# Layer 0 scores of a head pair: four half-height matmuls, or two full-height ones over a block-diagonal k

## What was changed

q and k of an octet get tiles of their own. k's tile has two blocks; head e of a pair writes its 64 partitions into block e, and GpSimd writes zeros, once, into the other 64 partitions of each block. A matmul over all 128 partitions then gives the scores of both heads side by side. For the first 128 queries only the first 128 keys are computed (2 x 128 columns), for the second 128 queries all keys (2 x 256). PSUM is indexed by query block instead of by head.

```diff
-        qkT = sb("qkT", [P, 2, 2, PAIRS, S], F32R)
+        qT = sb("qT", [P, 2, PAIRS, S], F32R)
+        kT = sb("kT", [P, 2, 2, PAIRS, S], F32R)
...
-                        sp.dma_start(qkT[to, at, 0, :, :].bitcast(F32).rearrange("p m n -> p (m n)"),
+                        sp.dma_start(qT[to, at, :, :].bitcast(F32).rearrange("p m n -> p (m n)"),
                                      bcast(q, [DH0, 2, PAIRS * S])).then_inc(octet_loaded[at], 16)
...
-                        sp.dma_start(qkT[to, at, 1, :, :].bitcast(F32).rearrange("p m n -> p (m n)"),
+                        sp.dma_start(kT[to, at, e, :, :].bitcast(F32).rearrange("p m n -> p (m n)"),
                                      k).then_inc(octet_loaded[at], 16)
...
+                if i == 0:
+                    pe.wait_ge(k_zeroed, 2)
                 for j in range(SK):
-                    for e in range(2):
-                        r = slice(64 * e, 64 * e + 64)
-                        last = pe.matmul(s_ps[:, e, j * S:(j + 1) * S], qkT[r, at, 0, m, j * P:(j + 1) * P],
-                                         qkT[r, at, 1, m, :], start=True, stop=True)
+                    keys = slice(0, (j + 1) * P)
+                    out = s_ps[:, j, 0:2 * (j + 1) * P].rearrange("p (e n) -> p e n", e=2)
+                    last = pe.matmul(out, qT[:, at, m, j * P:(j + 1) * P], kT[:, at, :, m, keys], start=True, stop=True)
...
-                    dve.tensor_tensor_reduce(pr[:, i % 2, e, lo:hi], s_ps[:, e, j * S:j * S + hi - lo], rel[:, lo:hi],
+                    dve.tensor_tensor_reduce(pr[:, i % 2, e, lo:hi], s_ps[:, j, e * (hi - lo):(e + 1) * (hi - lo)], rel[:, lo:hi],
...
+                    if g == 5:
+                        pool.wait_ge(wq_lo, len(BY_DVE))
+                        pool.wait_ge(w_lo, len(BY_POOL))
+                        for e in range(2):
+                            pool.memset(kT[64 * e:64 * e + 64, :, 1 - e, :, :].bitcast(F32), 0.0).then_inc(k_zeroed, 1)
+                            pool.wait_ge(k_zeroed, e + 1)
```

More of the change, by code:

```diff
@@ L312, in layer0 @@
         octet_loaded = [sem(f"a_octet_loaded{i}") for i in range(2)]
-        const_loaded, rel_loaded, ident_loaded = (sem("a_" + n) for n in ("const_loaded", "rel_loaded", "ident_loaded"))
+        const_loaded, rel_loaded, ident_loaded, k_zeroed = (
+            sem("a_" + n) for n in ("const_loaded", "rel_loaded", "ident_loaded", "k_zeroed"))
         w_hi, wq_lo, w_lo, lnv_ready, mhalf_set, v_ones, gp_full = (
```

## The computation

```python
qkv = jnp.clip(jnp.einsum('bsd,ed->bse', hidden_states, Wqkv), -8.0, 8.0)
q, k, v = jnp.split(qkv, [512, 1024], axis=-1)
q = _layer_norm(q, q_ln_w, q_ln_b); k = _layer_norm(k, k_ln_w, k_ln_b)
...                                   # reshaped to 32 heads of 16
scores = jnp.einsum('bqhd,bkhd->bhqk', q, k) * 16 ** (-0.5)
scores = scores + slopes[None, :, None, None] * rel[None, None]
scores = jnp.where(causal[None, None], scores, -1e30)
probs = jax.nn.softmax(scores, axis=-1)
out = jnp.einsum('bhqk,bkhd->bqhd', probs, v).reshape(B, S, D_MODEL)
```

## Baseline

| what | value |
|---|---|
| median of three runs | 1222.0 us (1221.33 to 1224.58) |
| profiled execution, its own time | 1220.82 us |
| its span in the profile | 1218.8 us |
| TensorE busy, whole span | 1139.7 us (94%) |
| TensorE busy, 0 to 120 us | 104.78 us |
| TensorE busy, 120 to 480 us (slots of layer 0) | 348.24 us of 360 |
| VectorE, ScalarE, GpSimd busy, 120 to 480 us | 238.35, 177.43, 166.59 us |
| granted TensorE clock, 120 to 480 us | 1.00 of full speed |
| the 256 score matmuls, first and last start | 92.1 and 467.4 us |
| the weight-load side idle just before the scores | 10.7 us in 64 times |

### Profiler output for the unedited kernel

One profiled execution on the slowest core, in us unless ns is written; L12 is line 12 of the kernel. 1 busy time (PEld: TensorE's weight loads), 2 busy tenths in 40 slices (PEclk: granted clock), 3 DMA queues, 4 the chain that ended last, 5 costly groups with the idle time before them and its releaser, 6 DMA issues.

```text
span 1218.8 us, 20009 instructions
## 1 busy us (share of the span) xinstructions
PE 1139.7 (94%) x6808; PEld 921.6 (76%) x6808; DVE 857.1 (70%) x2383; ACT 562.9 (46%) x1413; POOL 576.7 (47%) x431
## 2 busy tenths in 40 slices
PE   7998899999999999269999999999999999999998
PEld 5786677777777777247788888888888888888886
DVE  7976576667667575566767677767676867676777
ACT  4435455455455443215553545445535444454343
POOL 5767655253546230435743643625436336355241
PEclk9999999999999999669999999999999999999999
DMA  7265663534544320530110200201102002011021
GB/s 254 99 208 174 180 175 114 173 93 134 154 124 139 105 70 1 207 119 27 52 35 1 81 7 19 70 1 46 43 1 78 10 18 69 2 44 44 1 87 70
DMA packets 47589, 101.39 MB, mean 83 GB/s; under 512 B 6017, under 2 KB 14849, under 8 KB 47489
## 3 DMA queue, kind: packets, MB, share of 16 engines
q1 hardware_dynamic: 47488, 100.11, 27.3%
HBM read 85.40 MB, written 14.68 MB: 82 GB/s over the span
## 4 chain that ended last, share of the span: by engine, by line
PE 34%; DVE 9%; ACT 6%; POOL 4%; issue 3%; DMA 1%; DVEq 0%; ACTq 0%; POOLq 0%
PE c_gp L144 8%; PE c_gp L146 8%; PE c_gp L145 8%; ACT c_pr L1434 5%; DVE c_cross L1530 3%; PE c_gp L1374 3%; POOL c_w_l L1672 2%; PE c_s_ps L1347 2%; PE c_t_ps L1364 2%; DVE c_p_l L1569 1%; PE c_gp L1378 1%; DVE c_pr L1562 1%; DMA c_w_raw<-in_w 1%; DVE c_q_rot L1537 1%; POOL c_q_rot L1682 1%
## 5 line engine op out<-in xcount | busy, mean ns | idle before, releaser
L144 PE MATMUL c_gp<-xnT_h,c_w_h 128*128 128x512 f32 x384 | 155.9, 406 | 8.8 <-POOL c_w_l L1672 8.8
L145 PE MATMUL c_gp<-xnT_l,c_w_h 128*128 128x512 f32 x384 | 152.9, 398 | 0.0
L146 PE MATMUL c_gp<-xnT_h,c_w_l 128*128 128x512 f32 x384 | 152.8, 398 | 0.0
L1672 POOL TENSOR_TENSOR c_w_l<-c_w_raw,c_w_h 128x512 fp32r<-128x512 f32 x80 | 103.4, 1298 | 71.1 <-ACT c_w_h L1409 71.1
L1434 ACT ACTIVATE c_pr<-c_pr,c_negm 128x128 f32<-128x128 f32 (+1 forms) x256 | 113.0, 443 | 40.3 <-DVE c_negm L1552 40.0
L738 ACT ACTIVATE a_pr<-a_pr,a_negm 128x128 f32<-128x128 f32 (+1 forms) x256 | 98.9, 449 | 55.9 <-DVE a_negm L871 55.9
L1682 POOL TENSOR_TENSOR c_q_rot<-c_q_rot,c_cross 128x512 f32<-128x512 f32 x64 | 82.7, 1292 | 82.1 <-DVE c_q_rot L1537 82.0
L877 DVE TENSOR_TENSOR a_pT_l<-a_t_ps,a_pT_h 128x384 f16<-128x384 f32 x128 | 71.1, 556 | 59.9 <-ACT a_pT_h L744 57.1
L1530 DVE TENSOR_TENSOR c_cross<-c_gp,c_sin 64x512 f32<-64x512 f32 x160 | 110.2, 689 | 4.1 <-PE c_gp L146 0.5
L144 PE MATMUL c_gp<-c_w_h,c_oT_h 128*128 128x512 f32 x256 | 105.0, 410 | 8.3 <-DVE c_v_l L1541 8.1
L1552 DVE CUSTOM_DVE_ANT_0 c_pr<-c_s_ps,c_causal 128x128 f32<-128x128 f32 (+1 forms) x256 | 73.8, 353 | 40.2 <-PE c_s_ps L1347 39.9
(11 more groups left out here) (174 smaller groups left out, 3107.5 us busy)
## 6 DMA issues: line engine op xcount, KB each, us to landing
c_w_raw<-in_w SPq DMA_DIRECT2D x80, 256.0 KB, 2.6
a_qkT<-qs SPq DMA_DIRECT2D x128, 128.0 KB, 4.0
a_raw_z<-in_gu_z SPq DMA_DIRECT2D x14, 512.0 KB, 4.5
a_raw_w<-in_gu_w SPq DMA_DIRECT2D x14, 512.0 KB, 3.6
a_raw_s<-in_gu_s SPq DMA_DIRECT2D x14, 512.0 KB, 4.0
qs<-a_qs_h SPq DMA_DIRECT2D x16, 256.0 KB, 2.5
qs<-a_qs_l SPq DMA_DIRECT2D x16, 256.0 KB, 2.3
a_raw_z<-in_dn_z SPq DMA_DIRECT2D x7, 512.0 KB, 4.4
```

Source lines behind the costliest of these rows:

```text
L144: pe.matmul(out, lh, rh, start=(k == ks[0]), stop=False)
L145: pe.matmul(out, lh, rl, start=False, stop=False)
L146: last = pe.matmul(out, ll, rh, start=False, stop=(k == ks[-1]))
L1672: pool.tensor_tensor(w_l[:, u, :], w_raw[:, n % RAW, :], w_h[:, u, :].bitcast(F32), ALU.subtract).then_inc(w_lo, 1)
```

## A guess before measuring

TensorE was taken to bound layer 0's attention slots (busy 348.24 of 360 us). Saving 0.28 us per slot, 18 us over 64, less 4 us given back and layer 1 untouched, gave net 14 us: 1208 us, range 1201 to 1215.

## Timing with the edit

Change in run time: -0.72%.

The changed kernel takes 1214.25 us (median of five, 1212.98 to 1217.24) against 1224.58 us for the kernel before in the same runs. The ratio, taken over all five executions of each and not from the two medians, is 0.9928, 95% interval 0.9907 to 0.995: 8.8 us of 1222, between 6.1 and 11.4. The profiled execution took 1217.24 us, its span 1215.0 us; both profiled executions lie off their medians, on opposite sides, so the two traces differ by less (3.8 us) than the times. They serve for slot-by-slot comparison.

What follows compares the result with a forecast made beforehand.

Steps and rivals of the forecast that it cites:

- The path: Layer 0's attention slots, about 92 to 470 us: TensorE bounds them, and each of 64 gets 0.28 us shorter, 18 us.
- what is given back: Second transposes sharing a buffer: 20 waits for VectorE lengthen, at most 5.6 us, taken as 4 us of the 18.
- zeroing: GpSimd's two memsets in the projection stage, ahead of the first slot: delay it 1 us at most, if at all.
- The term that was priced: Second transposes' waits for VectorE, 20 times: a quicker score set only lengthens them, at most 5.6 us, taken as 4.
- The strongest rival: Score matmuls: full-height ones run at half pace (0.64 us), each slot grows 0.2 us, 1235 us; slower given 0.03.

## Afterwards

### Why the direction was right and the gain too large

**The main cause.** A set of half-height matmuls between full-height ones costs TensorE 0.29 us besides its own work, and the change takes that away. Ahead of the scores the transposes took 0.43 us instead of 0.25, with the weight loads idle for 0.17 us before each of 64 sets; behind them the next matmul took 0.34 us instead of 0.23. After the change both are gone and the set takes 0.44 us against 0.43. With the half-height matmuls put back on the new tiles the kernel took 1224.1 us, a ratio of 1.0009 (0.9994 to 1.0025), and the idle time was back (10.9 us in 64 times).

With full-height matmuls that compute the excluded keys too, as many columns as before but in a row, the kernel took 1218.1 us: faster than before by 4.4 us, slower than the change by as much. So the height alone brings about half of the gain, and the columns left out the other half. In one slot: 0.29 us for entering and leaving saved, 0.12 us lost because the heads no longer run in pairs (the same columns take 0.55 us in a row and 0.43 in pairs), 0.11 us saved by 256 columns less. Fewer instructions (two for four) are an unlikely source, as the short matmuls with v start 0.02 to 0.03 us apart in the same trace; four full-height matmuls were not tried.

The Trainium skill, TensorEngine Tiling (Array Packing), Key Properties, says that "Mode switching requires drain"; these traces agree in that the weight loads stop before the set, with the price above. The page also has different tiles run in parallel; here that is the saving of 0.12 us, less than half of what entering and leaving cost.

**The path: right for half of the slots.** The prediction held that TensorE bounds the attention slots and that each becomes 0.28 us shorter, 18 us in all. In 33 of the 63 intervals from one score set to the next it was 0.26 to 0.31 us, as forecast.

**The step that failed: what is given back.** The prediction let 4 us of the 18 go, for at most 20 waits of 0.28 us for VectorE's split, and nothing for any other wait; zeroing was to cost 1 us at most. So it arrived at a gain of 14 us and 1208 us. The measured gain is 8.8 us (6.1 to 11.4), and the time of 1214.25 us lies at the very top of the range of 1201 to 1215. In the two traces, which are only 3.8 us apart, the saving of 0.28 us in each of the 63 intervals went like this:

- The term that was priced came out about right. 13 slots did not change at all (4.90, 5.03, 5.22 us and a few more lengths, the same in both) and 6 became shorter by only 0.05 to 0.17 us: 4.7 us given back where 4 were taken. The reason, as read in one of the 13, is a longer chain than the shared buffer of the transposes: ScalarE's cast of the first set stood behind four exponentials of 1.55 us together, which hang on VectorE's split of the transposes before and on a step of the FFN, both released by work that starts ahead of the scores. From one second set of transposes to the next it is 4.87 us in either kernel.
- What was put at nothing was VectorE's wait for a transfer of FFN weights, which GpSimd's earlier work releases. When TensorE and VectorE come sooner, they wait longer (1.31 us became 2.00). So four slots did not merely gain nothing, they grew, by 2.38 us together: 3.5 us fewer than forecast. Two more, which grew by 1.74 us, fall in stretches at a lower clock: 2.3 us fewer.
- The first five slots, still mixed with the tail of the projection stage, gave nothing: 2.26 us were lost there in this trace, 3.7 us fewer than forecast. The zeroing is not shown to be the reason: moved into idle time it left the kernel at 1215.0 us. Why the start of the fifth set varies by some 3 us between traces is open.

That the missing part is indeed in the waits was tried by moving ScalarE's cast ahead of the second head's exponentials and VectorE's first use of the weights one place later, in both kernels. The kernel before got no faster by it (1224.2 us), but with it the full-height scores were worth 13.6 us (about 3 either way) instead of 8.8. Between these two kernels 11 of the 13 slots that had not changed now differed by 0.19 to 0.29 us. With the cast alone moved, in the changed kernel, the time stayed (1214.5 us), as the wait for the weights grew from 10.4 to 14.4 us. So these waits do hold back part of the gain. The share of each is read from single traces, and the remainder up to 18 us was not tried further.

**The strongest rival** (full-height matmuls at half pace, put at 0.64 us a set; at 0.234 us for 512 columns, half pace would be 0.70) did not come: the set takes 0.44 us, so the distance between k's two blocks costs nothing that shows.

### What to carry to other kernels

Half-height matmuls that stand alone between full-height ones can cost more in the change of height than pairing saves; read it from the starts of the neighbours and from idle weight loads, not from the matmuls' own lengths. When pricing a saving on a bounding engine, ask for each repeating stage which chain joins one period to the next and whether the saved work is in it; a stage whose engine is 97% busy can still be paced elsewhere in 13 of 63 periods. The number of waits already in the trace is no ceiling for what is given back, since a transfer released by another engine's earlier work can absorb what other periods gained.

### What the runs showed of the hardware

The granted clock fell to half for a stretch of 3.4 us about slot 33 in the changed kernel, where it had been full before. Windows 284 to 292 and 292 to 300 us, before and then after (length, then busy us and instructions of TensorE, weight loads, VectorE, ScalarE, GpSimd, then TensorE's clock, DMA share, GB/s):

```profile
284.00:292.00 8.00, 6.79 (x54) 5.09 (x53) 4.64 (x13) 3.46 (x8) 3.82 (x2) 1.00 0.47 150
292.00:300.00 8.00, 8.00 (x57) 6.29 (x58) 5.50 (x23) 4.18 (x11) 0.00 (x0) 1.00 0.72 180
```

```profile
284.00:292.00 8.00, 5.95 (x47) 4.85 (x46) 4.79 (x14) 3.46 (x8) 3.80 (x2) 0.95 0.52 162
292.00:300.00 8.00, 8.00 (x50) 6.31 (x50) 4.22 (x17) 3.16 (x8) 0.00 (x0) 0.84 0.63 165
```

In the window ahead, whose last 0.8 us belong to the fall, TensorE was busy 5.95 us of 8 instead of 6.79, since its wait for VectorE's split there had grown from 1.21 to 2.05 us. The slot took 7.29 us instead of 5.99; in the kernels with half-height matmuls put back and with zeroing moved it fell as well (7.60 and 7.31 us), and in that with all keys it did not (5.83). So 1.3 to 1.6 us hang on one such stretch, about a sixth of the whole gain. That the longer wait brings the fall is not shown. The clock fell behind waits of 1.70 us (half-height matmuls put back), 2.05 (the change) and 2.09 (zeroing moved), but not behind 1.80 (all keys) or 2.37 (cast first only), so its length alone does not decide it.
